# Last stage of a convolution and linear-attention kernel: float32r output product from split quotients, float32 q projection

**Trace summary.** One profiled execution on the slowest core, in us unless ns is written; L12 is line 12 of the kernel. 1 busy time (PEld: TensorE's weight loads), 2 busy tenths in 40 slices (PEclk: granted clock), 3 DMA queues, 4 the chain that ended last, 5 costly groups with the idle time before them and its releaser, 6 DMA issues. The chain is left out here.

```text
span 1285.9 us, 36359 instructions
## 1 busy us (share of the span) xinstructions
PE 1216.3 (95%) x12641; PEld 971.6 (76%) x12641; DVE 988.2 (77%) x1953; ACT 712.2 (55%) x1355; POOL 525.7 (41%) x431
## 2 busy tenths in 40 slices
PE   5999999999999938999999999999999889999998
PEld 4988888888888827888888888888888755555554
DVE  5878878787788746888888888888888467777777
ACT  4656666666666525666666666666666443333332
POOL 4433333333333315554545454545445133333331
PEclk9999999999999979999999999999999999999999
DMA  2578779787699879987778888878886347777663
GB/s 90 157 210 257 229 212 273 221 255 219 201 270 286 246 220 285 300 267 246 254 251 258 265 265 247 255 254 252 246 259 188 110 148 204 209 206 206 207 201 114
DMA packets 221653, 290.77 MB, mean 226 GB/s; under 512 B 15952, under 2 KB 165968, under 8 KB 209328
## 3 DMA queue, kind: packets, MB, share of 16 engines
q1 hardware_dynamic: 221616, 290.29, 74.8%
HBM read 188.80 MB, written 119.54 MB: 240 GB/s over the span
## 5 line engine op out<-in xcount | busy, mean ns | idle before, releaser
L778 POOL TENSOR_TENSOR rim<-halo,consts 64x512 f32<-64x512 f32 x192 | 256.7, 1337 | 275.6 <-PE ps_dw L822 235.9
L821 PE MATMUL ps_dw<-own,taps 128*128 128x256 f32 x768 | 234.5, 387 | 24.6 <-POOL rim L778 21.7
L909 ACT COPY own<-raw_stage 128x512 f32<-128x512 f32 x192 | 214.6, 1137 | 32.4 <-DMA raw_stage<-raw_qkv 23.5
L822 PE MATMUL ps_dw<-rim,taps 128*128 128x256 f32 x768 | 230.3, 382 | 0.0
L967 DVE COPY rim<-raw_stage 32x448 f32<-32x448 f32 x192 | 169.1, 881 | 15.5 <-DMA raw_stage<-raw_qkv 9.7
L822 PEld LDWEIGHTS ps_dw<-rim,taps 128*128 128x128 f32 x768 | 147.1, 192 | 20.3
L821 PEld LDWEIGHTS ps_dw<-own,taps 128*128 128x128 f32 x768 | 132.2, 192 | 39.1 <-issue 22.1
L530 POOL TENSOR_TENSOR x_lo<-x_in,x_hi 128x512 fp32r<-128x512 f32 x64 | 81.4, 1272 | 173.3 <-ACT x_hi L481 173.3
L1178 PE MATMUL ps_p<-q_over_den,fold 128*128 128x512 f32 x256 | 126.7, 618 | 0.0
L539 POOL TENSOR_TENSOR x_lo<-x,x_hi 128x512 fp32r<-128x512 f32 x64 | 82.1, 1283 | 104.0 <-ACT x_hi L509 104.0
L916 ACT COPY dw_t<-ps_tr 128x512 f32<-128x512 f32 x128 | 74.5, 582 | 80.7 <-PE ps_tr L834 80.7
(11 more groups left out here) (139 smaller groups left out, 2511.0 us busy)
## 6 DMA issues: line engine op xcount, KB each, us to landing
taps<-in_taps SPq DMA_DIRECT2D x48, 1024.0 KB, 7.6
raw_stage<-raw_qkv SPq DMA_DIRECT2D x48, 1024.0 KB, 7.3
raw_qkv<-raw_stage SPq DMA_DIRECT2D x15, 3072.0 KB, 12.4
halo<-side_pixels SPq DMA_DIRECT2D x92, 191.2 KB
x_in<-in_x SPq DMA_DIRECT2D x64, 256.0 KB, 3.7
x_steps<-x SPq DMA_DIRECT2D x64, 256.0 KB, 3.6
q_aggregated<-raw_stage SPq DMA_DIRECT2D x16, 1024.0 KB, 6.3
raw_stage<-q_aggregated SPq DMA_DIRECT2D x64, 256.0 KB, 3.6
```

The source lines that it names most:

```text
L778: pool.tensor_tensor(dst, src, inside, ALU.mult).then_inc(side_done, 1)
L821: pe.matmul(ps_dw[k % 2][:, c, :], taps[s][:, 0, 2 * k + c, :], own[k][:, c, :], start=True, stop=False)
L822: mm = pe.matmul(ps_dw[k % 2][:, c, :], taps[s][:, 1, 2 * k + c, :], rim[k][:, c, :], start=False, stop=True)
L909: act.copy(own[k][:], raw[s][:, :, 2 * k:2 * k + 2].rearrange("p t c -> p c t")).then_inc(own_done, 1)
```

**Timings so far.**

| | before |
|---|---|
| median of 3 runs | 1295.73 us (1294.09 to 1297.26) |
| the profiled execution, its time | 1287.69 us |
| its span in the profile | 1285.9 us |
| TensorE matmul busy, whole span | 1216.3 us (95%) |
| VectorE busy | 988.2 us (77%) |
| ScalarE busy | 712.2 us (55%) |
| GpSimd busy | 525.7 us (41%) |
| granted TensorE clock, as a share of full speed | 0.988 |
| stage C: first matmul of the steps | at 1033.66 us |

**Reference program.**

```python
x = a + o * Wp[0]                                   # softmax attention along each row of the image (stage A)
qkv = jnp.einsum('oc,bchw->bohw', w_qkv, x)         # 8 x 128 x 64 x 64 in, 384 channels out
dw  = conv_general_dilated(qkv, w_dw, 5x5, depthwise)
agg = jnp.einsum('goi,bgihw->bgohw', w_pw, dw)      # groups of 8 channels
# linear attention over 32 heads of 8 (16 of qkv, 16 of agg)
kv  = jnp.einsum('bhnd,bhne->bhde', relu(k), [v, 1])
out = jnp.einsum('bhnd,bhde->bhne', relu(q), kv)
att = out[..., :-1] / (out[..., -1:] + 1e-15)
p   = jnp.einsum('oc,bchw->bohw', w_proj, att)      # then the batch norm's scale and bias
return x + p
```

**Change tried.** In stage C the operands of the output product, the quotient and the folded matrix, are split in high and low parts, and the product is done in three float32r terms for each half (six matmuls). The q projection is one float32 product with the unsplit weights `wq_t` and x1. The rounding of x1 on ScalarE and its subtraction on GpSimd go; the rounding and the subtraction of the quotient (2 x 512 columns a step) come. Once for each image, the next folded matrix is rounded and subtracted too. The output product runs four steps behind instead of three, the result five instead of four. `wq_t` is one more copy in the preparation.

```diff
+            act.copy(keep["wq_t"][:], wqkv_t[:, 0:C])
...
-    LAST = 4
+    LAST = 5
...
-        x1_hi, x1_lo = sb("x1_in_hi", [P, 2, STEP], F32R), sb("x1_in_lo", [P, 2, STEP], F32R)
-        fold = [sb(f"fold{i}", [P, FOLD]) for i in range(2)]
+        fold = [sb(f"fold{i}", [P, 2 * QUADRANT]) for i in range(2)]
+        over_hi, over_lo = sb("over_hi", [P, 2, 2, STEP], F32R), sb("over_lo", [P, 2, 2, STEP], F32R)
+        fold_hi = [sb(f"fold_hi{i}", [P, 2 * C], F32R) for i in range(2)]
+        fold_lo = [sb(f"fold_lo{i}", [P, 2 * C], F32R) for i in range(2)]
...
-                pe.wait_ge(x1_lo_done, n + 1)
+                pe.wait_ge(x1_loaded[j % BATCH_STEPS], 16 * (batch(it, j) + 1))
                 if past(n, 1):
                     pe.wait_ge(q_out, n)
-                pe.matmul(ps_q[:], keep["wqkv_hi"][:, 0:C], x1_hi[:, j % 2, :], start=True, stop=False)
-                pe.matmul(ps_q[:], keep["wqkv_lo"][:, 0:C], x1_hi[:, j % 2, :], start=False, stop=False)
-                pe.matmul(ps_q[:], keep["wqkv_hi"][:, 0:C], x1_lo[:, j % 2, :], start=False, stop=True).then_inc(q_mm, 1)
+                pe.matmul(ps_q[:], keep["wq_t"][:], x1[j % BATCH_STEPS], start=True, stop=True).then_inc(q_mm, 1)
...
-                pe.wait_ge(over_done, n + 1)
+                if j % BATCH_STEPS == 0:
+                    pe.wait_ge(fold_lo_done, batch(it, j) + 1)
+                pe.wait_ge(over_lo_done, n + 1)
                 if past(n, 2):
                     pe.wait_ge(result_done, n - 1)
-                weights = fold[j // BATCH_STEPS]
+                high, low = fold_hi[j // BATCH_STEPS], fold_lo[j // BATCH_STEPS]
                 for s in range(2):
-                    mm = pe.matmul(ps_p[j % 2][:], weights[:, s * C:(s + 1) * C], q_over[:, j % 2, s, :], start=s == 0, stop=s == 1)
+                    at = slice(s * C, (s + 1) * C)
+                    pe.matmul(ps_p[j % 2][:], high[:, at], over_hi[:, j % 2, s, :], start=s == 0, stop=False)
+                    pe.matmul(ps_p[j % 2][:], low[:, at], over_hi[:, j % 2, s, :], start=False, stop=False)
+                    mm = pe.matmul(ps_p[j % 2][:], high[:, at], over_lo[:, j % 2, s, :], start=False, stop=s == 1)
                 mm.then_inc(p_mm, 1)
...
-                if within(i3, LOOPS):
-                    outputs(n - 3, j3)
+                if within(i4, LOOPS):
+                    outputs(n - 4, i4, j4)
...
+            def over_upper(n, j):
+                act.wait_ge(over_done, n + 1)
                 if past(n, 2):
-                    act.wait_ge(q_mm, n - 1)
-                act.copy(x1_hi[:, j % 2, :], x1[j % BATCH_STEPS]).then_inc(x1_hi_done, 1)
+                    act.wait_ge(p_mm, n - 1)
+                act.copy(over_hi[:, j % 2], q_over[:, j % 2]).then_inc(over_hi_done, 1)
+
+            def fold_upper(b, i):
+
+                if past(b, 2):
+                    act.wait_ge(p_mm, BATCH_STEPS * (b - 1))
+                act.copy(fold_hi[i][:], folds[:, bass.ds(b * FOLD, 2 * C)]).then_inc(fold_hi_done, 1)
 
             def slot(it, j):
                 n = PAIR * it + j
-                (ix, jx), (id_, jd) = back(it, j, -1, PAIR), back(it, j, 1, PAIR)
-                if within(ix, LOOPS):
-                    x1_upper(n + 1, ix, jx)
+                (id_, jd), (io, jo) = back(it, j, 1, PAIR), back(it, j, 3, PAIR)
+                if within(io, LOOPS):
+                    over_upper(n - 3, jo)
...
-            def x1_lower(n, j):
-                pool.wait_ge(x1_hi_done, n + 1)
-                pool.tensor_tensor(x1_lo[:, j % 2, :], x1[j % BATCH_STEPS], x1_hi[:, j % 2, :].bitcast(F32), ALU.subtract).then_inc(x1_lo_done, 1)
+            def over_lower(n, j):
+                pool.wait_ge(over_hi_done, n + 1)
+                if past(n, 2):
+                    pool.wait_ge(p_mm, n - 1)
+                pool.tensor_tensor(over_lo[:, j % 2], q_over[:, j % 2], over_hi[:, j % 2].bitcast(F32), ALU.subtract).then_inc(over_lo_done, 1)
...
-                pool.tensor_copy(fold[i][:], folds[:, bass.ds(b * FOLD, FOLD)]).then_inc(fold_ready, 1)
+                pool.wait_ge(fold_hi_done, b + 1)
+                pool.tensor_tensor(fold_lo[i][:], folds[:, bass.ds(b * FOLD, 2 * C)], fold_hi[i][:].bitcast(F32), ALU.subtract).then_inc(fold_lo_done, 1)
+                pool.tensor_copy(fold[i][:], folds[:, bass.ds(b * FOLD + 2 * C, 2 * QUADRANT)]).then_inc(fold_ready, 1)
...
                     if past(n, 4):
-                        dve.wait_ge(p_mm, n - 3)
+                        dve.wait_ge(over_lo_done, n - 3)
```

More of the change, by code:

```diff
@@ L1083, in phase_c @@
         sums_ready, fold_ready = sem("sums_ready"), sem("fold_ready")
-        x1_hi_done, x1_lo_done = sem("c_x1_hi_done"), sem("c_x1_lo_done")
         q_mm, q_out = sem("q_mm"), sem("q_out")
@@ L1087, in phase_c @@
         spread_mm, over_done = sem("spread_mm"), sem("over_done")
+        over_hi_done, over_lo_done = sem("over_hi_done"), sem("over_lo_done")
+        fold_hi_done, fold_lo_done = sem("fold_hi_done"), sem("fold_lo_done")
         p_mm, result_done = sem("p_mm"), sem("result_done")
@@ L1132, in _, with project @@
             ident = keep["consts"][:, IDENT:IDENT + P]
-            def project(n, j):
-                pe.wait_ge(x1_lo_done, n + 1)
+            def project(n, it, j):
+                pe.wait_ge(x1_loaded[j % BATCH_STEPS], 16 * (batch(it, j) + 1))
                 if past(n, 1):
                     pe.wait_ge(q_out, n)
-                pe.matmul(ps_q[:], keep["wqkv_hi"][:, 0:C], x1_hi[:, j % 2, :], start=True, stop=False)
-                pe.matmul(ps_q[:], keep["wqkv_lo"][:, 0:C], x1_hi[:, j % 2, :], start=False, stop=False)
-                pe.matmul(ps_q[:], keep["wqkv_hi"][:, 0:C], x1_lo[:, j % 2, :], start=False, stop=True).then_inc(q_mm, 1)
+                pe.matmul(ps_q[:], keep["wq_t"][:], x1[j % BATCH_STEPS], start=True, stop=True).then_inc(q_mm, 1)
             def denominators(n, it, j):
@@ L1152, in denominators @@
                     q = q2[j % BATCH_STEPS] if s else q1[:, j % 4, :]
-                    sums = weights[:, 2 * C + s * QUADRANT:2 * C + (s + 1) * QUADRANT]
+                    sums = weights[:, s * QUADRANT:(s + 1) * QUADRANT]
                     for t in range(STEP_TILES):
@@ L1169, in spread_inverses, with outputs @@
                 mm.then_inc(spread_mm, 1)
-            def outputs(n, j):
-                pe.wait_ge(over_done, n + 1)
+            def outputs(n, it, j):
+                if j % BATCH_STEPS == 0:
+                    pe.wait_ge(fold_lo_done, batch(it, j) + 1)
+                pe.wait_ge(over_lo_done, n + 1)
                 if past(n, 2):
                     pe.wait_ge(result_done, n - 1)
-                weights = fold[j // BATCH_STEPS]
+                high, low = fold_hi[j // BATCH_STEPS], fold_lo[j // BATCH_STEPS]
                 for s in range(2):
-                    mm = pe.matmul(ps_p[j % 2][:], weights[:, s * C:(s + 1) * C], q_over[:, j % 2, s, :], start=s == 0, stop=s == 1)
+                    at = slice(s * C, (s + 1) * C)
+                    pe.matmul(ps_p[j % 2][:], high[:, at], over_hi[:, j % 2, s, :], start=s == 0, stop=False)
+                    pe.matmul(ps_p[j % 2][:], low[:, at], over_hi[:, j % 2, s, :], start=False, stop=False)
+                    mm = pe.matmul(ps_p[j % 2][:], high[:, at], over_lo[:, j % 2, s, :], start=False, stop=s == 1)
                 mm.then_inc(p_mm, 1)
@@ L1182, in slot @@
                 n = PAIR * it + j
-                (i1, j1), (i2, j2), (i3, j3) = (back(it, j, lag, PAIR) for lag in (1, 2, 3))
+                (i1, j1), (i2, j2), (i4, j4) = (back(it, j, lag, PAIR) for lag in (1, 2, 4))
                 if within(it, LOOPS):
-                    project(n, j)
+                    project(n, it, j)
                 if within(i2, LOOPS):
@@ L1217, in _ @@
                     slot(it, j)
-            for j in range(3):
+            for j in range(4):
                 slot(LOOPS, j)
@@ L1222, in _ @@
         def _(act):
-            def x1_upper(n, it, j):
-                act.wait_ge(x1_loaded[j % BATCH_STEPS], 16 * (batch(it, j) + 1))
+            def over_upper(n, j):
+                act.wait_ge(over_done, n + 1)
                 if past(n, 2):
-                    act.wait_ge(q_mm, n - 1)
-                act.copy(x1_hi[:, j % 2, :], x1[j % BATCH_STEPS]).then_inc(x1_hi_done, 1)
+                    act.wait_ge(p_mm, n - 1)
[4 more added lines that the diff above has]
+                act.copy(fold_hi[i][:], folds[:, bass.ds(b * FOLD, 2 * C)]).then_inc(fold_hi_done, 1)
             def slot(it, j):
                 n = PAIR * it + j
-                (ix, jx), (id_, jd) = back(it, j, -1, PAIR), back(it, j, 1, PAIR)
-                if within(ix, LOOPS):
-                    x1_upper(n + 1, ix, jx)
+                (id_, jd), (io, jo) = back(it, j, 1, PAIR), back(it, j, 3, PAIR)
+                if within(io, LOOPS):
+                    over_upper(n - 3, jo)
                 if within(it, LOOPS):
```

(26 more changed lines are left out.)

**Effect.** Change in run time: -0.61%.

The changed kernel took 1286.67 us in the median of 5 executions (1284.04 to 1290.24), the kernel before 1294.09 us (1293.41 to 1297.26, 5 executions): a ratio of 0.9939 with a 95% interval of 0.9917 to 0.996, so 7.4 us less. So the two traces are compared stretch by stretch.

What follows compares the result with a forecast made beforehand. TensorE's own work was taken to set the last stage's step: 64 steps at 0.22 us less gave -14 us, the ends about +4.5, so about -9.5 and 1286.2 us. Likeliest 1286 us, range 1280 to 1295; chance of faster 0.86.

Steps and rivals of the forecast that it cites:

- the output product costs 1.82, or 0.455 per pass: Last stage, TensorE: four float32 passes at 0.455 us each would become six float32r passes, 1.38 us, 0.44 less a step.
- a step saves 0.22 us: Last stage: output product 0.44 us less, q projection 0.22 more; step from 3.84 to 3.62 us, 14 us less over 64.
- The q projection was mis-sized the other way: Last stage, TensorE: three float32r passes, 0.69 us, would become two float32 passes, 0.91 us, 0.22 more a step.
- The ends: Fill and drain of the last stage: one more step to fill, rounding and subtraction exposed in the drain; 4 to 5 us.
- GpSimd as no bound: Steady last stage: GpSimd's 1024-column subtraction, about 2.5 us, and ScalarE's rounding, about 1.1, both fit in the 3.62 us step.
- The strongest way to the other side: Last stage: GpSimd's subtraction slowed to about 4 us sets the step; about 1311 us. Chance of slower overall: 0.08.
- The role given to the extra step of lag: Last stage: it provides some 2 us of slack between the end of the subtraction and the output product, keeping TensorE the path.

**Why the prediction was right, and what in it was not.**

**Outcome.** The forecast was 1286 us and a gain of 9.5 us; the kernel took 1286.67 us, where the kernel before took 1294.09, a gain of 7.4 us (ratio 0.9939, interval 0.9917 to 0.996). The gain was forecast 2.1 us too large. That the time itself came within 0.5 us is luck for the other 1.6: the prediction counted down from 1295.73, the median of three executions of the kernel before, and with two more that median is 1294.09.

**The main cause.** The kernel is faster because TensorE sets the step of stage C, and its work in a step fell from 3.84 to 3.68 us over 64 steps: the output product fell from 1.82 us (four float32 passes) to 1.50 (six float32r passes), the q projection rose from 0.79 to 0.95. Each part alone moved the time as its passes say: the q projection alone made the kernel 10.2 us slower (step 4.00 us), the output product alone, with the low part of x1 left out, 16.9 us faster (step 3.53 us); together they give 6.7 us less, near the 7.4. (The low part of x1, had it been kept beside the quotient's, would have given GpSimd an estimated 1.28 + 2.39 = 3.67 us a step, more than the 3.53: the second half of the change takes that load away.) That TensorE sets the step is shown by its 50.00 busy us of 50 in both traces, and by the first of these two kernels, which was slower though ScalarE and GpSimd had lost all work on x1.

**The step that was mis-sized: "the output product costs 1.82, or 0.455 per pass", so that a step saves 0.22 us.** The trace of the kernel before shows weight loads of that product in its drain, one for each pass:

```profile
1276.81 0.19 PEld L1178 LDWEIGHTS ps_p<-q_over_den,fold 128*128 128x128 f32 x1 [0.24 <-issue]
...
1277.24 0.19 PEld L1178 LDWEIGHTS ps_p<-q_over_den,fold 128*128 128x128 f32 x1 [0.24 <-issue]
```

They stand 0.43 us apart, as in a full step (1162.31, 1162.73, 1163.16). So a float32 pass costs 0.43, and 1.82 is 4 x 0.43 and 0.10 that comes once, with the first pass behind the denominators' small tiles. The prediction's own terms showed that something was missing: 1.82, 0.69 and 1.23 add up to 3.74 us, 0.10 short of the step of 3.84. It spread the first 0.10 over four passes and then dropped it from the float32r product, priced at 6 x 0.23 = 1.38, though it stays there: the first of those passes takes 0.34 us and the product 1.50. So the product fell by 0.32 us and not by 0.44. The q projection was mis-sized the other way: the 0.10 at its border to the 32-row tiles of the inverses had been left out of its old price, which was 0.79 and not 0.69, and its new price is 0.95 and not 0.91, so it rose by 0.16 and not by 0.22. The two make 0.16 us a step instead of 0.22 (0.162 in the mean over all full steps), 64 x 0.162 = 10.4 us instead of 14.

The Trainium skill, page "TensorEngine Tiling (Array Packing)", section "Key Properties", says that a change of the tiling mode drains TensorE. The traces agree in place: one and the same float32r pass took 0.33 us behind the 128x32 tiles of the denominators and 0.22 behind 128x128 tiles. That it is a drain, and nothing else that the change of tile brings, no run here shows. The Trainium skill, page "FP8 and Floating Point Precision", section "TensorE Precision Notes", counts four passes through the array for true float32. Here the profile shows two instructions for such a matmul (each called a pass above), 0.43 us each, so 0.86 us against 0.23 for the float32r one: 3.7 times as much, near four.

**The ends.** Filling and draining were put at 4 to 5 us. By the two traces the last stage got 7.3 us shorter, and its steps alone would have made it 10.4, so the ends cost 3.1 us. The drain alone grew by 2.9 us (12.8 to 15.7 from the last full slot's output product to the end), with waits of TensorE of 1.22 and 0.77 us for GpSimd's subtraction in it; with half of that subtraction left out, one wait was gone and the stage was 1.0 us shorter. In the fill one more slot of 3.00 us stands ahead of the first output product, but it does a step's other work meanwhile, so it costs next to nothing. The two errors, 3.6 us too much gained in the steps and 1.4 too much lost at the ends, partly cancelled, which is luck too.

**What held.** The q projection and the output product were rightly seen as opposite in sign, and GpSimd as no bound: the subtraction, now of 1024 columns a step, took 2.39 us (put at 2.5), the rounding 1.05 (1.1), and the subtraction ended 2.0 us ahead of its use (some 2). Halving the subtraction left the step at 3.68 us. The strongest way to the other side, a subtraction slowed to 4 us beside VectorE, did not occur. The role given to the extra step of lag was right and larger than the sum made it look: with the output product three steps behind instead of four, the kernel took 1315.5 us, 1.3% more than the kernel before, with steps of 4.06 us in the mean in which TensorE waited for GpSimd.

**What to carry to other kernels.**

When a pass is priced from start to start, take a pass from the middle of a group, and price the border between groups by itself: a group's total divided by its passes carries the border into every product that the change makes longer, and loses it where passes get cheaper. When work is moved to an idle engine in the chain ahead of the bounding one, add up the whole chain (here 2.1 us from the start of the spread inverses to the end of VectorE's products, 1.1 on ScalarE, 2.4 on GpSimd) against the lag that the program gives it: with the output product three steps behind, ScalarE and GpSimd looked less loaded than with four steps (25.61 and 30.18 busy us of 50 against 26.44 and 33.74), and the kernel was some 28 us slower. And where two profiled executions differ by as much as the change is worth, measure from a landmark that both have to the end.

**What the hardware showed that was not expected.**

In the products that fold the weights, just ahead of the steps of stage C, TensorE's granted clock fell to half, its 1.2 GHz level, after it had idled most of some 3 us (the first row of each block: busy 0.34 of 2 us in the kernel before, 0.51 of 2 us in the changed one). Stretches of 2 us, with length, then the busy time of TensorE, its weight loads, VectorE, ScalarE and GpSimd, the granted clock, the DMA share and GB/s; the kernel before first:

```profile
1021.00:1023.00 2.00, 0.34 (x8) 0.20 (x2) 1.21 (x7) 0.39 (x1) 0.00 (x0) 1.00 0.00 0
1023.00:1025.00 2.00, 1.08 (x6) 1.08 (x7) 1.95 (x4) 0.23 (x1) 1.68 (x1) 0.77 0.50 118
1025.00:1027.00 2.00, 2.00 (x11) 2.00 (x10) 0.02 (x1) 1.07 (x2) 0.00 (x0) 0.50 1.00 345
1027.00:1029.00 2.00, 2.00 (x18) 2.00 (x17) 0.40 (x1) 0.00 (x0) 0.00 (x0) 0.87 0.95 290
```

```profile
1028.00:1030.00 2.00, 0.51 (x30) 0.30 (x15) 1.19 (x7) 0.00 (x0) 0.00 (x0) 0.95 0.00 0
1030.00:1032.00 2.00, 0.90 (x4) 0.91 (x5) 1.62 (x4) 0.00 (x0) 0.00 (x0) 0.50 0.46 111
...
1036.00:1038.00 2.00, 2.00 (x12) 2.00 (x11) 1.25 (x3) 0.00 (x0) 0.00 (x0) 0.50 0.98 325
1038.00:1040.00 2.00, 2.00 (x11) 2.00 (x11) 0.60 (x4) 0.00 (x0) 0.00 (x0) 0.50 1.05 404
1040.00:1042.00 2.00, 2.00 (x18) 1.84 (x17) 0.00 (x0) 1.07 (x2) 0.00 (x0) 0.99 0.33 125
```

The same matmuls ran at the low level for all of 1030 to 1040 us in the changed kernel and for a much shorter time in the kernel before, and the stretch from the first of them to the first q projection took 12.4 us against 9.7. In four further kernels built from these two, one of them with the old output product, it took 12.0 to 12.4 us.

Farther ahead, in the softmax attention, which both kernels have alike, the clock fell in the one profiled execution and not in the other. Again the kernel before first, at corresponding places:

```profile
178.00:180.00 2.00, 1.00 (x6) 1.01 (x7) 0.76 (x4) 1.85 (x7) 1.43 (x2) 1.00 0.80 267
180.00:182.00 2.00, 2.00 (x16) 1.86 (x15) 1.79 (x6) 1.42 (x4) 1.13 (x1) 1.00 0.61 223
```

```profile
182.00:184.00 2.00, 1.09 (x4) 1.10 (x5) 0.76 (x3) 1.67 (x6) 1.52 (x2) 0.82 0.79 249
184.00:186.00 2.00, 2.00 (x7) 1.71 (x7) 1.64 (x5) 0.82 (x3) 1.03 (x1) 0.50 0.53 191
```

TensorE had been idle for about as long in both (busy 1.00 and 1.09 of 2 us, behind waits of 1.53 and 1.73 us). Of the 9.8 us by which the last stage begins later in the changed kernel's trace, 7.1 had arisen by the end of the softmax attention (the same wait of 1.28 us ends at 449.19 and at 456.31 us), next to nothing in the convolution behind it, and 2.7 in the folding. An estimate from the granted clock of all stretches of 2 us puts some 3.4 us of the 7.1 down to the clock; what the rest is stays open.

It was the profiled execution of the kernel before that stood out: its mean granted clock was 0.988, in eight other executions of that kernel 0.979 to 0.985, and in the five of the changed kernel 0.980 to 0.984. The medians agree: in the changed kernel and the four further ones their difference from the kernel before is met within 1.4 us by the difference in the last stage alone, which leaves no room for 2.3 to 2.7 us more ahead of it. So it is argued, from these two, that the change didn't lengthen the folding; a second trace of the kernel before, which would show it, there is not. Why the clock falls in one execution and not in another, no run here shows.
